# Wide heads: value gates chosen per pair of heads, row maxima of three pairs in halves, the broadcast 14 turns behind

## The diff under test

The value gates are computed as one sigmoid, but chosen pair by pair (`pair_gates`) straight into the pair's tile, all on VectorE, in place of the block for all heads and its round trip through DRAM. The maxima of the first three pairs are turned and sent in halves of four query tiles, and the second half of the entry's row steps moves into the turns (8 ahead of the first turn, not 20). Three row steps a turn are done in turns 0, 1 and 12 to 19, and one value tile a turn, two in turn 6. The output gates spread over turns 3 to 12 and are chosen by VectorE alone. The transposes follow the layer norm two tiles at a time and are copied out by two engines. ScalarE loads its tables in steps of their own. `bcast` runs 14 turns behind, not 9, so the last turn is 78, not 73.

```diff
-        self.due, rows, vs = [], self.rows(), chain(*(self.v(k) for k in range(1, 8)))
+        self.due, rows, vs = [], self.rows(), chain(*(self.v(k) for k in range(8)))
+        out.append(("table", 0, 0))
         for _ in self.norm_pieces("norm", 0):
             pass
-        out.extend([("consts", 0), ("rows", 0)])
-        self.qk_first(0)
-        self.qk_first(1)
-        out.extend([("round", 0, 0, 0), ("round", 0, 0, 1)])
-        out.append(("gate", 0, 0))
-        self.qk(1, 0)
-        tops = [[("top_a", 0, 0, 0)], [("top_b", 0, 0, 0)], [("top_c", 0, 0, 0)],
-                [("top_d", 0, 0, 0), ("gv_store", 0), ("gates_of", 0, 0), ("gates_first", 0)]]
-        for i in range(16):
+        out.extend([("rows", 0, 0), ("rows", 0, 1), ("table", 0, 1), ("cs", 0)])
+        self.qk_turned(0, 1)
+        self.qk_turned(0, 0)
+        out.append(("weights_q", 0, 1))
+        out.extend([("gate", 0, 0), ("round", 0, 0, 1), ("gate_s", 0), ("round", 0, 0, 0), ("pair_gates", 0, 0)])
+        out.append(("consts", 0))
+        for i in range(self.LEAD):
+            if i == 4:
+                out.extend([("gate", 0, 1), ("table", 0, 2)])
             next(rows)
-            if i % 3 == 1 and tops:
-                out.extend(tops.pop(0))
-            if i == 6:
-                out.append(("round", 0, 1, 0))
-            if i == 13:
-                self.qk(1, 1)
+        next(vs)
         out.extend(self.due)
         self.due.clear()
-        v0 = self.v(0)
-        for t in range(4):
-            next(v0)
-        out.append(("round", 0, 1, 1))
-        vs = chain(v0, vs)
-        for _ in range(self.LEAD):
-            next(rows)
+        for _ in range(3):
+            next(vs)
         first = self.gates_first()
         last = self.last_ffn()
         ahead = self.tables()
         for m in range(64 + self.BCAST + 1):
-            if m < 8:
+            if m <= self.GATES:
                 self.turn(m, rows, vs, first)
-                next(first, None)
             else:
                 self.turn(m, rows, vs, ahead if m >= 48 else iter(()))
             if m >= 64 + self.BCAST - 4:
...
-    LEAD = 4
-    SUMS, BCAST = 5, 9
+    LEAD = 8
+    SUMS, BCAST, GATES = 5, 14, 12
...
         part = lambda late: ((m - late) // 4, (m - late) % 4)
         due = lambda late: 0 <= (m - late) // 4 < 16
         if b < 1:
-            if d == 0 and m // 8 + 1 < 8:
-                out.append(("gates_of", *self.pair(m // 8 + 1)))
-            if d == 3 and m > 8:
+            if d == 7 and m > 8:
                 out.append(("out_weights", b, j))
             out.extend(("col", b, j, i // 8, i % 8) for i in (2 * d, 2 * d + 1))
-            next(rows, None)
-            next(rows, None)
+            for _ in range(3 if m < 2 or 12 <= m < 20 else 2):
+                next(rows, None)
...
             out.append(("sums", *self.of_half(h)))
-        if d == 0:
+        if d == 0 and m:
             self.qk(m // 8 + 2, 0)
+        if m < 2:
+            self.qk(1, m)
+        if m in (4, 6):
+            self.qk(2, m // 2 - 2)
         if due(self.BCAST + 1):
             ho, eo = part(self.BCAST + 1)
             out.append(("onto", *self.of_half(ho), eo))
             if eo == 3:
                 out.append(("collect", *self.of_half(ho)))
-        if m < 64:
+        if m == 2 or d == 4 and m < 48:
+            out.append(("pair_gates", *self.pair(m // 8 + 2 - (m == 2))))
+        for _ in range((0, 0, 0, 1, 1, 1, 1, 1, 1, 2, 2, 2, 3)[m] if m <= self.GATES else m < 64):
             next(ahead, None)
         out.extend(self.due)
         self.due.clear()
-        next(vs, None)
-        if m < 2 or 4 <= m < 6:
+        for _ in range(1 + (m == 6)):
             next(vs, None)
-        if d in (2, 4) and m // 8 + 2 < 8:
+        if m in (1, 2):
+            out.append(("round", 0, 1, m - 1))
+        if m in (6, 8):
+            out.append(("round", 0, 2, m // 2 - 3))
+        if d in (2, 4) and 8 < m and m // 8 + 2 < 8:
             out.append(("round", 0, m // 8 + 2, d // 2 - 1))
-        if d == 2 and m // 8 + 2 < 8:
+        if d == 2 and 8 < m and m // 8 + 2 < 8:
             self.qk(m // 8 + 2, 1)
...
                     self.out.append(("row", *self.pair(k), t, q))
-                    if t == NT - 1 and q == 1:
-                        self.out.append(("max_mm", *self.pair(k)))
-                        self.due.append(("max_t", *self.pair(k)))
+                    if q == 1 and t == (7 if k > 2 else t | 3):
+                        self.out.append(("max_mm", *self.max_step(k, t)))
+                        self.due.append(("max_t", *self.max_step(k, t)))
                     yield
+
+    def max_step(self, k, t):
+        return *self.pair(k), 2 if k > 2 else t // 4
+
+    def maxima(self, kind, k, t):
+
+        return self.n(kind, *self.max_step(k, t))
+
+    def max_parts(self, x):
+
+        return (NT, slice(0, NT)) if x == 2 else (4, slice(4 * x, 4 * x + 4))
...
             elif kind == "rows":
-                pe.wait_ge(self.ln_out, self.ln(("norm", b)))
-                r.empty(pe, step)
-                for i in range(NT):
-                    ins = pe.transpose(ps[:, i * 128:(i + 1) * 128], self.XN[:, i, :], c.ident[:, :])
+                r.empty(pe, step)
+                for i in range(4):
+                    t = 4 * j + i
+                    if t % 2 == 0:
+                        if t < 6:
+                            pe.wait_ge(self.xn_tile, t // 2 + 1)
+                        else:
+                            pe.wait_ge(self.ln_out, self.ln(("norm", b)))
+                    ins = pe.transpose(ps[:, i * 128:(i + 1) * 128], self.XN[:, t, :], c.ident[:, :])
                 ins.then_inc(*r.fill(step))
             elif kind == "gate":
...
             elif kind == "col":
                 t, qs = step[4], slice(512 * step[3], 512 * step[3] + 512)
-                pe.wait_ge(self.m_in, 96 * (self.turns(b, j) + 1))
+                pe.wait_ge(self.m_in, 96 * self.maxima("max_t", self.turns(b, j), 4 * step[3]))
...
-                if j == q == 0:
-                    pe.wait_ge(self.v_done, t + 1)
-                elif t == 0:
-                    pe.wait_ge(self.v_done, 8 * (j + 1))
+                if q == 0:
+                    pe.wait_ge(self.v_done, 8 * j + t + 1)
...
+            elif kind == "table":
+                load_table(c, s, (ACT.Sqrt, ACT.Sigmoid, ACT.Exp)[j], j)
...
-                v.tensor_tensor(groups(dst), groups(src), bcast(self.M1[:, :], 8), ALU.is_equal).then_inc(self.top_v, 1)
...
+                v.tensor_tensor(groups(dst), groups(src), bcast(self.M1[:, :], 8), ALU.is_equal).then_inc(*own.up())
+                own.wait()
...
                 if kind in ("top_a", "top_c"):
+                    wt = self.WT[:, :].unsqueeze(1).to_broadcast([128, 64, 8])
+                    v.tensor_tensor(groups(dst), groups(dst), wt, ALU.mult).then_inc(self.own_top, 1)
+                elif kind == "top_b":
+                    v.scalar_tensor_tensor(T2, T1, -2.0, SG, ALU.mult, ALU.add).then_inc(self.own_top, 1)
...
+    def pair_gates(self, v, own, j):
+        four = lambda x: x.rearrange("p t (h e) -> p t h e", h=2)
+        S = four(self.SG[0].rearrange("p (t c) -> p t c", t=NT)[:, :, 16 * j:16 * j + 16])
+        T1, T2, T3 = (four(self.CSN[0][:, 128 * u:128 * u + 128].rearrange("p (t c) -> p t c", t=NT)) for u in range(3))
+        M = self.CSN[0][:, 384:400].rearrange("p (t h) -> p t h", t=NT)
+        most = M.unsqueeze(3).to_broadcast([128, NT, 2, 8])
+        wt = self.WT[:, :].unsqueeze(1).unsqueeze(1).to_broadcast([128, NT, 2, 8])
+        self.r.taken(v, ("gate", 0, 0))
+        if j > 1:
+            self.r.taken(v, ("v", 0, j - 2, 7))
+        for src, T in ((S, T1), (T2, T3)):
             own.wait()
+            v.tensor_reduce(M, src, AX.X, ALU.max).then_inc(*own.up())
             own.wait()
+            v.tensor_tensor(T, src, most, ALU.is_equal).then_inc(*own.up())
+            own.wait()
+            v.tensor_tensor(T, T, wt, ALU.mult).then_inc(*own.up())
+            own.wait()
+            v.tensor_reduce(M, T, AX.X, ALU.max).then_inc(*own.up())
+            own.wait()
+            v.tensor_tensor(T, T, most, ALU.is_equal).then_inc(*own.up())
+            own.wait()
+            if T is T1:
+                v.scalar_tensor_tensor(T2, T1, -2.0, S, ALU.mult, ALU.add).then_inc(*own.up())
+        v.tensor_tensor(T1, T1, T3, ALU.add).then_inc(*own.up())
+        own.wait()
+        v.tensor_tensor(four(self.GVJ[j % 2][:, :, :]), S, T1, ALU.mult).then_inc(*own.up())
+        own.wait()
...
-            if step[0] in ("top_a", "top_b", "top_c", "top_d") and self.narrow(step[1], step[2]):
-                self.top(g, step)
-            elif step[0] == "qk" and step[2] > 0:
+            if step[0] == "qk" and step[2] > 0:
```

(107 more changed lines are left out.)

74 lines of the change are left out of this document (20 added, 54 removed).

## What the kernel has to compute

```python
def _gate(x, Wsel):                      # H = 16 heads, E = 8 experts, K = 2
    s = jax.nn.sigmoid(jnp.einsum('bsd,hed->bhse', x, Wsel))
    _, idx = jax.lax.top_k(s, K)
    mask = jax.nn.one_hot(idx, E, dtype=s.dtype).sum(-2)
    return s * mask

def _moe_attn(x, Wq, Wk, Wv, Wo, Wsel_v, Wsel_o):
    q = _rope(jnp.einsum('bsd,hdp->bhsp', x, Wq))
    k = _rope(jnp.einsum('bsd,hdp->bhsp', x, Wk))
    gv = _gate(x, Wsel_v)
    v = jnp.einsum('bsd,bhse,hedp->bhsp', x, gv, Wv)
    att = jax.nn.softmax(jnp.einsum('bhsp,bhtp->bhst', q, k) / np.sqrt(P), axis=-1)
    o = jnp.einsum('bhst,bhtp->bhsp', att, v)
    go = _gate(x, Wsel_o)
    return jnp.einsum('bhsp,bhse,hepd->bsd', o, go, Wo)
...
x = x + _L0_ffn_ref(_layernorm(x, axis=-1), ...)   # _moe_attn(src, ...) is its first step
```

## The kernel as it stood

| what | us |
|---|---|
| time, median of three | 1529.68 |
| profiled execution: its own time; span of its slowest core | 1530.58; 1528.7 |
| TensorE busy, whole span | 1252.6 (82%) |
| VectorE, ScalarE, GpSimd busy, whole span | 1053.3, 652.5, 584.7 |
| transposes at the entry of the wide heads begin | 299.33 |
| value gates of all heads chosen on VectorE (13 operations, 9 copies) | 322.75 to 354.40 |
| table load ahead of the first exponential | 371.11 |
| last product with the values begins | 1007.69 |

### One profiled run, no edit

One profiled execution on the slowest core, in us unless ns is written; L12 is line 12 of the kernel. 1 busy time (PEld: TensorE's weight loads), 2 busy tenths in 40 slices (PEclk: granted clock), 3 DMA queues, 4 the chain that ended last, 5 costly groups with the idle time before them and its releaser, 6 DMA issues.

```text
span 1528.7 us, 17183 instructions; the slowest of 8 cores (1517.6 to 1528.7 us)
## 1 busy us (share of the span) xinstructions
PE 1252.6 (82%) x5510; PEld 498.2 (33%) x5510; DVE 1053.3 (69%) x1288; ACT 652.5 (43%) x948; POOL 584.7 (38%) x352
## 2 busy tenths in 40 slices
PE   3988987444878999999999999995688885777699
PEld 1333333221323333333333333334223332211257
DVE  5899999488887767777677778775577732785112
ACT  4787785211323323233222232413336674357522
POOL 2787888411676555464646444630100000000000
PEclk7999999866999999999999999998659997579879
DMA  5461341200102101010101120100141000000000
GB/s 125 92 140 30 110 95 45 61 11 27 31 1 63 30 23 30 23 30 23 30 18 32 26 72 1 40 11 1 54 107 61 2 2 0 3 2 1 1 1 7
DMA packets 33017, 55.88 MB, mean 37 GB/s; under 512 B 8746, under 2 KB 14002, under 8 KB 32402
## 3 DMA queue, kind: packets, MB, share of 16 engines
q1 hardware_dynamic: 32932, 54.79, 14.0%
HBM read 47.06 MB, written 3.80 MB: 33 GB/s over the span
## 4 chain that ended last, share of the span: by engine, by line
PE 47%; DVE 11%; ACT 8%; issue 8%; POOL 5%; DMA 1%; SPq 1%; DVEq 0%; POOLq 0%; ACTq 0%
PE ps L1444 6%; PE ps L1417 6%; PE ps L1399 6%; PE ps L2453 5%; PE ps L1378 4%; ACT shared L1569 3%; PE ps L2425 2%; PE ps L2773 2%; ACT n_P L2528 2%; POOL s_PA L1974 2%; PE ps L2782 2%; DVE n_MX L2596 2%; DVE s_MX L1741 2%; PE ps L2395 2%; PE ps L1403 1%
## 5 line engine op out<-in xcount | busy, mean ns | idle before, releaser
L1974 POOL TENSOR_TENSOR s_PA<-s_PA,shared 128x1024 f32<-128x1024 f32 x96 | 229.1, 2386 | 79.1 <-ACT shared L1569 71.5
L1569 ACT ACTIVATE shared<-ps 128x1024 f32<-128x1024 f32 x128 | 130.9, 1024 | 272.6 <-PE ps L1403 269.7
L2596 DVE TENSOR_REDUCE n_MX<-ps 128x2 f32<-128x1024 f32 (+1 forms) x160 | 165.4, 1061 | 61.0 <-PE ps L2395 34.0
L861 POOL TENSOR_TENSOR m_PR<-m_HH,m_CS 128x512 f32<-128x512 f32 x128 | 162.2, 1279 | 42.3 <-PE ps L582 11.0
L2528 ACT ACTIVATE n_P<-ps 128x1024 f32<-128x1024 f32 (+2 forms) x160 | 138.7, 892 | 68.0 <-PE ps L2406 44.9
L1741 DVE TENSOR_REDUCE s_MX<-ps 128x2 f32<-128x1024 f32 x128 | 147.3, 1195 | 4.5 <-PE ps L1387 4.4
L1399 PE MATMUL ps<-s_QK 64*128 64x512 f32 x512 | 141.6, 629 | 8.0 <-DVE XTB L1733 4.4
L1733 DVE TENSOR_TENSOR XTB<-ps,s_GVJ 128x1024 f32<-128x1024 f32 x64 | 78.2, 1223 | 90.6 <-PE ps L1378 88.4
L582 PE MATMUL ps<-m_PR,ident 128*128 128x512 f32 x256 | 132.1, 603 | 3.4 <-POOL m_PR L861 3.0
L1444 PE MATMUL ps<-s_OG,s_WO 128*128 128x512 f32 x256 | 127.4, 620 | 0.7 <-DVE s_OUTT L1785 0.5
L1417 PE MATMUL ps<-shared,s_V 128*64 128x512 f32 x512 | 126.0, 613 | 0.0
(11 more groups left out here) (363 smaller groups left out, 1971.5 us busy)
## 6 DMA issues: line engine op xcount, KB each, us to landing
m_CS<-m_rows_c SPq DMA_DIRECT2D x64, 256.0 KB, 10.1
m_BS<-m_rows_c SPq DMA_DIRECT2D x16, 256.0 KB, 12.2
s_WV<-in_s_v SPq DMA_DIRECT2D x8, 512.0 KB, 3.7
s_WO<-in_s_o SPq DMA_DIRECT2D x8, 512.0 KB, 4.4
g_w<-in_g_w SPq DMA_DIRECT2D x2, 2048.0 KB
s_TA<-XTB SPq DMA_DIRECT2D x56, 64.0 KB, 2.3
s_GS<-s_gt SPq DMA_DIRECT2D x48, 32.0 KB, 2.6
n_parts<-XTB SPq DMA_DIRECT2D x12, 128.0 KB
```

The source lines that it names most:

```text
L861: g.tensor_tensor(self.PR[n % 4][:, :], self.HH[n % self.NHH][:, :], self.CS[k % self.NCS][:, :], ALU.mult).then_inc(self.prod_done, 1)
L1569: s.activation(self.P[g % 4], ps, ACT.Exp).then_inc(*r.take(step))
L1974: g.tensor_tensor(PA, PA, P, ALU.add).then_inc(self.add_done, 1)
L2596: v.tensor_reduce(self.MX[:, q, :, hp, t:t + 1], ps.rearrange("p (h n) -> p h n", h=2)[:, :, 0:width], AX.X, ALU.max).then_inc(*r.take(step))
```

## A guess before measuring

TensorE should set the wide heads' time, but does so only from about 500 us on. Less idle time 25.5 us, plus 4 for clock, minus 2 for pair gates, about 27 us, gives 1503 us, range 1489 to 1519.

## On the chip

Change in run time: +0.69%.

| | before | after |
|---|---|---|
| time, median | 1529.12 us (1527.43 to 1530.13) | 1539.49 us (1537.91 to 1642.99) |
| profiled execution: its own time; span of its slowest core | 1530.58; 1528.7 | 1541.07; 1539.2 |
| first exponential | 384.89 us | 336.08 us |
| last product with the output weights ends | 1035.0 us | 1046.4 us |

The kernel became slower: the ratio after to before is 1.0069 (95% interval 1.0054 to 1.0085), about 10.5 us. Ratios leave out executions that the chip disturbed, medians and ranges do not.

What follows compares the result with a forecast made beforehand.

Steps and rivals of the forecast that it cites:

- The first column product some 35 us sooner: Ahead of the first column product: gate block, 8 of 16 row maxima, earlier transposes and table loads bring it some 35 us sooner.
- about 21 us of choosing and 8 row maxima, 9.3 us: Before the first column product: 13 gate operations with their copies, about 21 us, and 8 maxima, 9.3 us, leave VectorE's way.
- VectorE at about 9 us a turn in the first 14 turns, against 10: First 14 turns: VectorE stays the limit with returned maxima and gates, about 9 us a turn against 10; idle returns partly.
- a slice an eighth as wide: Ahead of the first column product, only one pair's gates remain to be chosen, on a slice an eighth as wide.
- the pairs that are chosen later got 2 us in the sum: Dense turns: pair gates that break into them were charged 2 us against the gain.
- TensorE's idle time from 55.5 to 30 us between 320 and 500 us: Between 320 and 500 us: TensorE's idle time falls to about 30 us instead of 55.5, gone for good.
- the clock did not give 4 us: TensorE between 320 and 500 us: a higher granted clock was to give 4 us more.
- The five turns' delay as work moved, not removed: Broadcasts put off five turns: the tail pays 5 x 2.37 = 12 us of TensorE, which leave the early turns as well.
- GpSimd's halt as the way to the other side: GpSimd halts every four turns for the late broadcast; exponentials held 3 us, 13 times, lose 39 us: about 1541 us; slower: 0.07.

## Afterwards

### Why the prediction was wrong

The prediction was 1503 us, within 1489 to 1519; the changed kernel took 1539.49 us.

**The main cause.** The early start was won and then spent in VectorE's queue; what was left did not pay for the delayed broadcast. The first exponential came 48.8 us earlier (336.1 against 384.9 us), at turn 14 the lead was 17.9 us. In turns 0 to 13 VectorE was busy 150.0 of 178.1 us, 56.2 of them with choosing gates, in pieces of up to 14 us (388.1 to 402.0 us) that stood ahead of PSUM tiles for which TensorE waited, up to 12.6 us at a time. With nothing chosen in the turns (a kernel that leaves the output gates and the later pairs' value gates unchosen) these turns took 131.2 us instead of 178.1 and the kernel's ratio to the one before was 0.9797 instead of 1.0069. That the kernel ended slower, and not merely no faster, is mostly the delay's: on the kernel before, a broadcast 14 turns late instead of 9, with the weights' fetch moved as in the change, gave a ratio of 1.0049; and the changed kernel with 10 turns instead of 14, and the output gates chosen by turn 8 instead of 12, came from 1.0069 to 1.0020.

**The first column product some 35 us sooner.** Right in kind and too small: 382.35 to 334.70 us, 47.7 us. The prediction named about 21 us of choosing and 8 row maxima, 9.3 us, that leave the way to the first column. The change takes 12 row steps from it (8 instead of 20), at the same price some 13.9 us (an estimate from 3.48 us for three), and the transposes begin at 291.43 instead of 299.33 us. What each of these is worth was not measured apart.

**VectorE at about 9 us a turn in the first 14 turns, against 10.** This is the step that failed. A turn took 12.7 us (178.1 / 14). VectorE's own work was 8.4 us of it, near the forecast, 2.3 us was waiting for GpSimd that counts as busy, and 2.0 us was idle. The load was right and the turn was not: each engine works off one order of steps and only three PSUM tiles go round, so a chain of choosing stops TensorE, and afterwards VectorE waits for TensorE in its turn. Taking the choosing out of the turns took 46.7 us off VectorE and 46.9 us off the turns, though VectorE had not been full (150.0 of 178.1 us). Two terms of the chain were missed as well. First, the choosing for one pair was counted as a slice an eighth as wide, and the pairs that are chosen later got 2 us in the sum. An instruction on 128 columns takes 0.29 us, on 1024 columns 1.23 us, so an eighth of the width costs nearly a quarter of the time, and thirteen of them cost 4.2 us. The Trainium skill, VectorE: DVE Perf Modes, section "The TRN2 errata", states a fixed cost per instruction and advises tiles of 512 elements or more; the two durations agree with a fixed part, about 0.16 us if the rest goes by width (an estimate from the two). Second, the prediction had seen a full-width operation of 3.27 us beside ones of 1.23 us and did not ask what stretched it. It began 0.15 us after one of GpSimd's instructions (323.84 us), and those of 1.23 us ran while GpSimd was idle. The same holds for the narrow ones: with GpSimd silent the thirteen took 4.2 us (309.17 to 313.35), in turn 2, with GpSimd at work until 366.94 us, 10.1 us (359.63 to 369.69). In the entry before, GpSimd had almost nothing to do, so the block ran nearly free of this. With six of every seven sums of GpSimd cut from 1024 to 32 columns in turns 0 to 15, the waits fell from 31.7 to 9.8 us, turns 0 to 13 from 178.1 to 161.1 us and the kernel from a ratio of 1.0069 to 0.9977. That is the share of the waits; the own work of the choosing was not taken away by itself. The Trainium skill, SBUF — State Buffer, section "Who interferes with whom", says that a DVE instruction with two SBUF inputs contends with a GpSimd instruction that reads SBUF; the trace agrees, down to the reductions, which read one input and stay at 0.29 us.

**TensorE's idle time from 55.5 to 30 us between 320 and 500 us.** It was 51.9 us, and the clock did not give 4 us but took some: with holes of up to 12.6 us in TensorE's work it was 0.82 between 400 and 440 us, where it had been 0.96.

**The five turns' delay as work moved, not removed.** The tail grew as forecast, by 11.8 us from the first exponential of turn 63 to the last output product (32.6 to 44.4 us; 12 had been said), and the delay alone on the kernel before let the head gain 10.9 us. Two things were wrong. In the changed kernel the head shows no gain by it, as VectorE's queue set the time there: with 10 turns instead of 14, turns 0 to 13 took 176.0 us against 178.1 and the tail 34.4 against 44.4. And something is lost between: with the delay on the kernel before, the lead fell from 12.8 us at turn 21 to 3.9 us at turn 45.

**GpSimd's halt as the way to the other side.** It is real: GpSimd waited for the broadcast 14 times, 91.2 us in all in the changed kernel. But it did not hold back the exponentials by 3 us each time. With the delay on the kernel before, its late sums collided with VectorE's short instructions three times in 24 turns, and the lead lost 8.9 us there. The changed kernel lost only 2.3 us in the same turns. The time of 1541 us named for this case was close to the 1539.49 us measured by luck: it came from halts that were not there at this size, and what is missing in fact is the entry's gain.

**Between turn 14 and turn 63.** Here the changed kernel's lead of 17.9 us shrinks to 0.5 us: 4.6 us go in turns 14 to 20, 2.3 us in turns 21 to 44, and 10.5 us in turns 45 to 62. In the last stretch TensorE has more to do, 155.0 us against 147.2. The value products of the kernel before and of the changed one there:

```profile
L1378 PE MATMUL ps<-s_WV,XTB 128*128 128x512 f32 x44 | 20.7, 592 | 0.0
```

```profile
L1376 PE MATMUL ps<-s_WV,XTB 128*128 128x512 f32 x56 | 26.4, 594 | 0.0
```

Twelve matmuls, three value tiles, are 5.7 us that the kernel before had done by turn 13 (72 value products in turns 0 to 13 against 60). The prediction's sum has no term for them. The stretch is 7.5 us longer than before with nothing chosen in the turns too, and 2.0 us longer with the delay alone on the kernel before, so neither the choosing nor the delay explains most of it. The rest of the 17.4 us was not measured apart.

### What to carry to other kernels

When work moves off an entry into turns, look at its longest unbroken piece and not only at what the engine's mean load leaves free: with few buffers between two engines, a chain of 10 us on one was a hole on the other. Price it with the durations that it will have in its new company. Breaking it into pieces of one or two instructions is the next thing to try; no run here did. Small instructions with two SBUF operands ran at their own length where GpSimd was silent; an eighth of the width cost a quarter of the time here, and then waited. A step put off by some turns needs its buffers and its place in the DMA queue checked: here one constant changed from 9 to 14 cost 1.4% with the fetch where it was, and 0.5% with the fetch moved.

### What the runs showed of the hardware

- A VectorE instruction with two SBUF inputs, 0.29 us by itself, took 2.32 us beside a GpSimd instruction of 2.34 us, and ended 0.16 us after it; those with one SBUF input beside it took 0.27 to 0.29 us. VectorE's busy time in the profile contains such waits: a mean of 968 ns against 292 ns for the same line and shape is the sign.
- After TensorE had stood still for 12.62 us, eight matmuls took 3.46 us instead of 1.94; the granted clock was 0.59 from 390 to 403 us and 0.54 from 403 to 408 us.
- One DMA in SyncE's queue whose wait ends late holds all behind it: 177.4 us of waits of one line, a table late for VectorE by 18.82 us, and 11.01 us without work on TensorE behind that.
